# Routing through PSUM, fewer warming products, a weight quarter rounded by Pool, and a shorter combination of experts, in a fused Mamba, attention and mixture-of-experts kernel

**Profiler page.** The page is one execution under the profiler, slowest core; times in us unless marked ns, Lnnn a source line. Parts: engine busy times, 40 slices in busy tenths (PEclk is TensorE's granted clock), DMA queues, the critical chain, the costliest instruction groups (busy, mean ns, idle before and its releaser), DMA issues.

```text
span 132.1 us, 2155 instructions; the slowest of 8 cores (130.7 to 132.2 us)
## 1 busy us (share of the span) xinstructions
PE 111.4 (84%) x756; PEld 100.6 (76%) x756; DVE 96.5 (73%) x198; ACT 69.2 (52%) x153; POOL 56.3 (43%) x59
## 2 busy tenths in 40 slices
PE   4986987399999999910999999967999899988962
PEld 4975875289999887900799999955897799988961
DVE  2646499996899728699169999886565639969791
ACT  3039789999999541520257672004703666774000
POOL 6205200899969936999000299803111000074000
PEclk9999999855999999995599999999999999999998
DMA  3893077999797000000039900000000018950001
GB/s 82 152 243 148 10 156 268 243 283 290 119 216 309 20 0 0 0 0 0 2 126 173 234 27 0 5 2 0 0 0 0 0 24 206 169 164 0 5 0 40
DMA packets 4490, 12.28 MB, mean 93 GB/s; under 512 B 782, under 2 KB 2304, under 8 KB 3968
## 3 DMA queue, kind: packets, MB, share of 16 engines
q1 hardware_dynamic: 4336, 12.12, 36.3%
q10 hardware_dynamic: 144, 0.03, 0.2%
HBM read 11.96 MB, written 0.18 MB: 92 GB/s over the span
## 4 chain that ended last, share of the span: by engine, by line
PE 55%; DVE 17%; ACT 7%; DMA 7%; issue 6%; POOL 5%; SPq 1%; DVEq 0%; POOLq 0%; ACTq 0%
PE ps L963 12%; DMA wt_rem<-wt 6%; PE ps L1004 5%; PE ps L882 5%; PE ps L949 5%; PE ps L1005 4%; PE ps L1009 4%; DVE spread_w L770 4%; PE ps L877 2%; PE ps L876 2%; PE ps L875 2%; PE ps L1051 2%; DVE ps L806 2%; ACT dA_space L454 2%; PE ps L1131 2%
## 5 line engine op out<-in xcount | busy, mean ns | idle before, releaser
L780 DVE TENSOR_TENSOR ps<-sg,ps 128x512 f32<-128x512 f32 x22 | 15.3, 694 | 8.6 <-PE ps L1009 6.8
L368 POOL TENSOR_TENSOR sg<-sg,wt_rem 128x512 f32<-128x512 f32 x6 | 7.7, 1291 | 30.0 <-DMA wt_rem<-wt 16.9
L708 DVE TENSOR_TENSOR_SCAN st<-dA_space,ps 128x512 f32<-128x512 f32 x15 | 17.6, 1207 | 1.9 <-PE ps L949 1.0
L346 POOL TENSOR_TENSOR st<-st,c_rows 128x512 f32<-128x512 f32 x15 | 18.5, 1284 | 0.0
L963 PE MATMUL ps<-st,ident 128*128 128x256 f32 x64 | 17.4, 420 | 1.3 <-POOL st L346 1.3
L507 ACT ACTIVATE sg<-ps 128x512 f32<-128x512 f32 x22 | 12.9, 596 | 7.3 <-PE ps L1009 7.2
L524 ACT CAST inner_parts<-ps 128x512 fp32r<-128x512 f32 x22 | 12.8, 583 | 5.4 <-DVE ps L780 5.4
L963 PEld LDWEIGHTS ps<-st,ident 128*128 128x128 f32 x64 | 13.0, 214 | 3.2 <-POOL st L346 1.5
L784 DVE TENSOR_TENSOR inner_parts<-ps,inner_parts 128x512 fp32r<-128x512 f32 x22 | 15.1, 684 | 0.1
L454 ACT ACTIVATE dA_space<-delta,A 128x255 f32<-128x255 f32 x32 | 14.2, 502 | 0.6 <-DVE delta L660 0.6
L882 PE MATMUL ps<-ident 128*128 128x128 f32 x82 | 12.0, 302 | 2.5 <-POOL ident L317 2.0
(11 more groups left out here) (184 smaller groups left out, 258.4 us busy)
## 6 DMA issues: line engine op xcount, KB each, us to landing
wt_all<-wt SPq DMA_DIRECT2D x2, 1024.0 KB, 9.7
up_raw<-up_w SPq DMA_DIRECT2D x2, 704.0 KB, 14.8
down<-down_w SPq DMA_DIRECT2D x1, 1408.0 KB, 22.2
wt_rem<-wt SPq DMA_DIRECT2D x4, 288.0 KB, 4.1
c_rows<-bc SPq DMA_DIRECT2D x2, 512.0 KB, 7.7
c_rows<-bc SPq DMA_DIRECT2D x1, 1024.0 KB, 12.7
gate_raw<-gate_w SPq DMA_DIRECT2D x2, 352.0 KB, 6.9
gate_raw<-gate_w SPq DMA_DIRECT2D x1, 704.0 KB, 8.3
```

The source lines that it names most:

```text
L346: nc.gpsimd.tensor_tensor(st[:, n % NST], st[:, n % NST], row, ALU.mult).then_inc(s["m_mulp"], 1)
L708: nc.vector.tensor_tensor_scan(out=out, data0=dA[:, n % NDA].rearrange(flat), data1=bank(2 + n % 4), initial=0.0, op0=ALU.mult, op1=ALU.ad ...
L780: nc.vector.tensor_tensor(two(u_bank(j)), sg[:, j], two(u_bank(j)), ALU.mult).then_inc(s["f_in"], 1)
```

**Old kernel.**

| what | us |
|---|---|
| time, median of 3 runs (133.91 to 134.17) | 133.96 |
| the profiled execution's own time | 133.99 |
| its span, slowest core (cores 130.7 to 132.2) | 132.2 |
| PE / DVE / ACT / POOL busy in the page (span 132.1) | 111.4 / 96.5 / 69.2 / 56.3 |
| TensorE busy from 57 to 62 us | 0.00 |
| granted clock of TensorE, 53 to 57 / 57 to 62 / 62 to 65 us | 1.00 / 0.63 / 0.50 |
| longest wait of TensorE from 55 to 80 us: L1051 on `spread_w` of L770 | 6.0 |
| POOL L346, one multiply of a state by its C row | 1.28 |
| DVE L770 in the second layer, 4 instructions in the chain of waits | 0.88 |
| DVE L816, adding the two halves of `acc`, first / second layer | 0.42 / 0.43 |
| start of the first `total` (L820), first / second layer | 88.13 / 128.53 |

**Task.**

```python
x = x + mamba(layernorm(x), ...)       # scan over 256 steps: 256 channels, 16 states
x = x + moe(layernorm(x), ...)         # first mixture of experts
x = x + gated_attention(layernorm(x), ...)
x = x + moe(layernorm(x), ...)         # second, with the same weights

def moe(x, router_w, w_gate, w_up, w_down):         # 8 experts, 352 inner columns
    probs = softmax(x @ router_w)
    top_vals, top_idx = top_k(probs, 2)
    weights = top_vals / sum(top_vals, axis=-1)
    for e in range(8):
        w_e = sum(weights * (top_idx == e), axis=-1)
        inter = (x @ w_up[e]) * silu(x @ w_gate[e])
        out = out + w_e[:, None] * (inter @ w_down[e])
```

**Patch.** Five things change. (1) The routing compares the indices with the expert numbers by one tensor_tensor whose output and first input lie in PSUM, and multiplies by the weights in a second one that reads PSUM; the copy `idxf` goes. The expert numbers are copied to PSUM once, after both residual matmuls of the first normalization. (2) The head has 2 and 1 warming products where it had 4 and 7, the last of them now behind `rstd`, and 2 new ones after the transposes. (3) The second quarter of the gate weights is rounded by Pool as soon as it has landed, and subtracted there at once. ScalarE rounds the other quarters, the two later ones after states 4 and 7. Pool takes `up_low(1)` ahead of the `rstd` powers. (4) The shares of the experts are added each right after it is weighted. (5) `acc[:, 1]` is added to the residual by TensorE, not to `acc[:, 0]` by VectorE.

```diff
-GATE_AT = (2, 4, 7)
+GATE_AT = (4, 7)
-WARM = {"scan": 6, "stats": 4, "power": 7, "norm0": 5, "norm1": 1, "norm2": 5}
+WARM = {"scan": 6, "stats": 2, "power": 1, "norm0": 5, "norm1": 1, "norm2": 5}
...
             gate_low(0)
-            pool.wait_ge(s["m_dx"], 1)
+            pool.wait_ge(s["d_gate1"], 16)
+            nc.gpsimd.tensor_copy(gate_hi[:, halves(1, 4)], gate_raw[:, halves(1, 4)]).then_inc(s["w_ghp"], 1)
             gate_low(1)
...
             up_low(0)
+            up_low(1)
             for c in range(NC):
                 norm_pow(0, c)
-            up_low(1)
...
-                nc.vector.tensor_copy(idxf[:], idx8[:, :, 0:2]).then_inc(s["r_if"], 1)
-                dve.wait_ge(s["r_if"], q + 1)
+                expert = bank(X_BANKS[1])[:, experts_at].unsqueeze(1).unsqueeze(1).broadcast_to([P, NC, 2, NE])
+                index = idx8[:, :, 0:2].unsqueeze(3).broadcast_to([P, NC, 2, NE])
+                chosen = bank(X_BANKS[1])[:, chosen_at].rearrange("p (c k e) -> p c k e", c=NC, k=2)
+                nc.vector.tensor_tensor(chosen, expert, index, ALU.is_equal).then_inc(s["r_sp"], 1)
+                dve.wait_ge(s["r_sp"], q + 1)
                 dve.wait_ge(s["r_w2"], q + 1)
-                for c in range(NC):
-                    for k in range(2):
-                        ins = nc.vector.tensor_scalar(spread_w[:, c, k], iota8[:], idxf[:, c, k:k + 1], w2[:, c, k:k + 1],
-                                                      ALU.is_equal, ALU.mult)
-                ins.then_inc(s["r_w"], 1)
+                each = w2[:].unsqueeze(3).broadcast_to([P, NC, 2, NE])
+                nc.vector.tensor_tensor(spread_w[:], chosen, each, ALU.mult).then_inc(s["r_w"], 1)
...
                 for i in range(PAIRS):
                     weigh_shares(q, i)
-                    if i > 1:
-                        add_shares(q, i - 1)
-                add_shares(q, PAIRS - 1)
+                    if i:
+                        add_shares(q, i)
                 dve.wait_ge(s["f_ac"], (PAIRS - 1) * (q + 1))
-                nc.vector.tensor_tensor(acc[:, 0], acc[:, 0], acc[:, 1], ALU.add).then_inc(s["f_fo"], 1)
-                dve.wait_ge(s["f_fo"], q + 1)
                 dve.wait_ge(s["f_dn"], ND * (q + 1))
...
                 keep_x(c)
+            dve.wait_ge(s["w_io8"], 1)
+            dve.wait_ge(s["n_rx"], NC)
+            nc.vector.tensor_copy(bank(X_BANKS[1])[:, experts_at], iota8[:]).then_inc(s["w_iop"], 1)
             experts(0)
...
-            pe.wait_ge(s["m_var"], 1)
+            pe.wait_ge(s["m_rstd"], 1)
             warm(5, WARM["power"])
             for c in range(NC):
                 pe.wait_ge(s["m_xm"], c + 1)
                 nc.tensor.transpose(bank(c)[:, 0:P], xn[:, c, :], ident[:]).then_inc(s["m_xt"], 1)
+            warm(5, 2)
...
+                pe.wait_ge(s["f_ac"], (PAIRS - 1) * (q + 1))
+                for c in range(NC):
+                    nc.tensor.matmul(x_bank(c), acc[:, 1, chunk(c)], ident[:], start=False, stop=False)
```

More of the change, by code:

```diff
@@ L72 @@
  d_b d_c0 d_c1 d_c2 d_wd d_wr d_wb d_out
- w_zero w_ident w_iota w_io8 w_one w_edge w_row w_cum w_cbias w_A w_gh w_gl w_uh w_ul w_rh w_rl w_vh w_vl w_dh w_dl w_q
+ w_zero w_ident w_iota w_io8 w_iop w_one w_edge w_row w_cum w_cbias w_A w_gh w_ghp w_gl w_uh w_ul w_rh w_rl w_vh w_vl w_dh w_dl w_q
  m_st m_ag m_var m_rstd m_xm m_xt m_xc m_ph m_tap m_tapa m_tapp m_h m_pg m_g m_xp m_xe m_dt m_abs m_e m_neg m_na m_v m_p m_ln m_delta
  m_dx m_dxp m_t m_brow m_brow2 m_xet m_btok m_dxt m_dxT m_diag m_dbxd m_dh m_dA m_dbx m_scan m_mulp m_mulv m_sum m_y m_yg m_out m_bs
- n_xc n_st n_ag n_var n_rstd n_xm n_xt n_hi n_lo
- r_lg r_sum r_top r_ix r_if r_half r_th r_w2 r_w
- f_G f_U f_sg f_in f_ih f_il f_wT f_wt f_rw f_dn f_tm f_ac f_fo f_to f_y
+ n_xc n_rx n_st n_ag n_var n_rstd n_xm n_xt n_hi n_lo
+ r_lg r_sum r_top r_ix r_sp r_half r_th r_w2 r_w
+ f_G f_U f_sg f_in f_ih f_il f_wT f_wt f_rw f_dn f_tm f_ac f_to f_y
  a_xt a_pb a_b a_q a_k a_pu a_u a_pv a_v a_sc a_rl a_sq a_av a_ua a_wo a_bs
@@ L153, in build @@
         w2 = sb("w2", [P, NC, 2])
-        idxf = sb("idxf", [P, NC, 2])
         spread_w = sb("spread_w", [P, NC, 2, NE])
@@ L221, in turned @@
             return bank((5, 1)[c] if l == 1 else 4 + c)[:, 0:P]
+        experts_at = slice(256, 256 + NE)
+        chosen_at = slice(288, 288 + NC * 2 * NE)
         def shares_bank():
@@ L305, in gate_low @@
             def gate_low(k):
-                pool.wait_ge(s["w_gh"], k + 1)
+                pool.wait_ge(s["w_ghp"], 1) if k == 1 else pool.wait_ge(s["w_gh"], max(k, 1))
                 cols = halves(k, 4)
@@ L477, in _ @@
                 if n in GATE_AT:
-                    gate_high(1 + GATE_AT.index(n))
+                    gate_high(2 + GATE_AT.index(n))
                 if n == 0:
@@ L763, in route @@
                 dve.wait_ge(s["r_ix"], NC * (q + 1))
-                dve.wait_ge(s["w_io8"], 1)
-                nc.vector.tensor_copy(idxf[:], idx8[:, :, 0:2]).then_inc(s["r_if"], 1)
-                dve.wait_ge(s["r_if"], q + 1)
-                dve.wait_ge(s["r_w2"], q + 1)
-                for c in range(NC):
-                    for k in range(2):
-                        ins = nc.vector.tensor_scalar(spread_w[:, c, k], iota8[:], idxf[:, c, k:k + 1], w2[:, c, k:k + 1],
-                                                      ALU.is_equal, ALU.mult)
-                ins.then_inc(s["r_w"], 1)
+                dve.wait_ge(s["w_iop"], 1)
+                expert = bank(X_BANKS[1])[:, experts_at].unsqueeze(1).unsqueeze(1).broadcast_to([P, NC, 2, NE])
[3 more added lines that the diff above has]
+                dve.wait_ge(s["r_sp"], q + 1)
+                dve.wait_ge(s["r_w2"], q + 1)
+                each = w2[:].unsqueeze(3).broadcast_to([P, NC, 2, NE])
+                nc.vector.tensor_tensor(spread_w[:], chosen, each, ALU.mult).then_inc(s["r_w"], 1)
             def inner_step(q, j):
@@ L994, in residual @@
                 pe.wait_ge(s["n_xc"], NC * l + c + 1)
-                nc.tensor.matmul(x_bank(c), ident[:], X[:, c, :], start=True, stop=False)
+                nc.tensor.matmul(x_bank(c), ident[:], X[:, c, :], start=True, stop=False).then_inc(s["n_rx"], 1)
             def columns(j, k):
```

**Effect.**

| | before | after |
|---|---|---|
| time, median us | 133.94 (133.47 to 134.17, 4 runs) | 122.55 (121.92 to 123.22, 4 runs) |
| profiled span, slowest core | 132.2 | 120.5 |
| PE / DVE / ACT / POOL busy, core 5 | 112.1 / 96.5 / 69.1 / 56.4 | 108.7 / 88.5 / 68.5 / 57.4 |

A forecast was written before the change was run, and what follows sets the result against it. Nearly all changes were taken to lie on the chain that sets the end: 1.8 + 1.6 + 5.5 + 2.3 + 0.3 + 0.8 = 12.3 us, taken as 11.6, giving 122.4 us, range 120.3 to 125.4.

The forecast's parts named there:

- The first routing and the clock behind it: First layer's routing: TensorE's 6.0 us wait goes, 5.5 us net; without the idle stretch at half clock, 2.3 us come back.
- Routing instructions with a PSUM operand would not wait for Pool: First routing: two instructions with a PSUM operand, like one that took 0.28 us beside Pool, done near 56.3 us.
- The head: Start of the kernel: with eight fewer warming products ahead, transposes follow the data at about 6.7 us, saving 1.8 us.
- the slower outcome: PSUM copy and routing instructions still wait for Pool, head projections and states at half clock: about 135.5 us; slower, chance 0.02.
- The states: State stage: Pool, freed of subtracting the second gate quarter there, starts earlier; 1.6 of 3 us counted, VectorE's scans bounding next.
- The second routing and the combinations: Second layer's routing gives 0.3 us; each combination of experts gives 0.4 us, 0.8 in all, the last down product holding `total`.
- The allowance: Whole kernel: 11.6 us taken from a sum of 12.3, since a released stage may run into VectorE in the experts.

The follow-up runs named there:

- the second chip: Chip of two runs: changed kernel with the second gate quarter rounded by ScalarE again, 126.05 us; the same with bias rows first, 126.20 us.

**Why the prediction came out right, and where a step of it missed.**

I had predicted 122.4 us, 11.6 less than before; measured are 122.55, 11.4 less. The main cause is the first routing. Five VectorE instructions of 8 or fewer columns, all operands in SBUF, took 7.26 us there (1.61 for the cast, 5.65 for the other four) because each waited for a Pool instruction to end, and TensorE waited 6.0 us for their table. The routing changed alone made the kernel 8.1 us faster (125.89 us), and the old five instructions with nothing but Pool held still during them took 0.17 and 0.87 us and made it 7.7 us faster.

- **The first routing and the clock behind it.** I had counted 5.5 us net for TensorE's wait, and 2.3 for the half clock at which it resumed. Right in mechanism. The stretch from the first `xn` to the transposes of the routing table is 5.95 us shorter. Behind that the transposes and products took 2.77 us less (17.88 to 15.11), with the granted clock at 1.00 in place of 0.50 to 0.56. So each of the two terms was about 0.45 us too small. The copy of the expert numbers cost little: from the first product to the logits' reduction 1.60 us against 1.36. The Trainium skill (TensorE: Matmul & The Clock Gate, "What's actually happening") ties the clock to how busy TensorE has been recently. The rows agree: TensorE was busy 0.00 us from 57 to 62 and resumed at 0.50, and with that idle stretch gone it ran at 1.00. The falls to 0.81 on the second chip came with TensorE busy throughout, so idle time does not account for every fall.
- **Routing instructions with a PSUM operand would not wait for Pool.** I had argued this from one instruction that took 0.28 us beside Pool, at 52.12 us. That Pool was at work then is seen in the timeline before:

```profile
51.53 1.68 POOL L351 TENSOR_TENSOR up_lo<-up_raw,up_hi 128x704 fp32r<-128x704 f32 x1
```

  It held for both new ones, 0.20 and 0.19 us, and for the copy of the expert numbers, 0.17 us beside Pool. With the same two instructions on SBUF operands, they took 1.38 and 1.59 us: the first ended 0.04 us after Pool's instruction and the second 0.05 us after Pool's next. The Trainium skill (SBUF — State Buffer, "Who interferes with whom") says that VectorE and GpSimd share a pair of SBUF ports, that a VectorE instruction with two SBUF inputs or in a 2-port mode needs it, and that whoever starts first holds it for the whole instruction. The trace agrees, by these ends.
- **The head.** I had counted 1.8 us for transposes that no longer queue behind warming products. Measured 1.72. The head does not run slower for its missing warming products: the first projections take 1.10 us before and after. So the slower outcome that I had named, in which the routing still waits and the head runs at half clock, did not come; its 135.5 us had been worked out from no row.
- **The states.** I had counted 1.6 us for Pool's earlier start on them. This step missed: 0.06 us on the slowest core. The price was well judged for a steady clock: there the place of the gate quarter is worth 1.5 us (28.18 to 26.67 us from the first scan to the first `xn`; 1.2 from the 27.85 of the one core of the kernel before whose clock held), and VectorE's scans did bound the stage next, as Pool then waits for a scan. But I had not looked at what else Pool waits for among the states. The bias rows, queued behind 1.4 MB of up weights, landed too late for a Pool that was now early: it waited 2.44 us on the slowest core, not at all on four others, and the cores that waited were the ones that ended late (119.5 to 120.5 us against 117.6 to 117.9). With the bias rows asked for first the wait was gone on all eight and the kernel took 120.69 us. I also left out what the earlier start does to TensorE's clock in the states. Before the change it fell on seven of eight cores: to 0.76 from 27 to 34 us on the profiled core 5, and further on six others, whose states took 1.2 to 1.4 us longer; after it, it fell on none. So on core 5 the earlier start was worth 2.50 us (29.17 to the 26.67 of the cores that did not wait), and the bias wait of 2.44 took all of it but 0.06.
- **An unseen cost.** Moving `up_low(1)` ahead of the `rstd` powers put a Pool instruction beside a small all-SBUF subtraction of VectorE, in the path to the first statistics: 0.78 us after the change (L752) where it took 0.16 before, and the first `xn` comes 0.55 us later for it. It is the trap that the routing was being freed from.
- **The second routing and the combinations.** I had counted 0.3 us and twice 0.4. Measured 0.44 and 0.36 + 0.40. As I had expected, the last down product then holds `total`, which waits 0.71 and 0.60 us for TensorE.
- **The allowance, and the luck in it.** I took 0.7 us off the sum of 12.3 for stages that would run into VectorE in the experts. Its size was about right, its reason was not: in the second layer the stretch of the products is unchanged (15.05 and 15.04 us). What was lost, 1.5 us, was lost in the states, and the routing and clock terms, each about 0.45 too small, made up for more than half of it. That the total came within 0.2 us is luck to that extent.

**What to carry to other kernels.**

When a VectorE instruction of a few columns takes over a microsecond, compare its end with the end of the Pool instruction beside it, and look for the same instruction where Pool is idle: the ratio (5.65 to 0.88 us here) is the price of the neighbour. An operand in PSUM, or a Pool that starts its long work some us later, takes it away. When an engine is to start earlier, list every wait in its own queue up to the end of the stage, DMA landings among them: the first one that was just met before becomes the new limit, and on eight cores it only has to be late on one.

**What the runs showed of the hardware that was not expected.**

Four all-SBUF instructions in a row did not wait for one Pool instruction together but for one each, as Pool's next instruction was served between them. The four of the kernel before took 1.59, 1.71, 1.31 and 1.31 us, beside these of Pool:

```profile
56.49 1.66 POOL L308 TENSOR_TENSOR gate_lo<-gate_raw,gate_hi 128x704 fp32r<-128x704 f32 x1
58.11 1.66 POOL L351 TENSOR_TENSOR up_lo<-up_raw,up_hi 128x704 fp32r<-128x704 f32 x1
59.74 2.48 POOL L382 TENSOR_TENSOR down_lo<-down,down_hi 128x512 fp32r<-128x512 f32 x2
```

The same 128 KB of bias rows landed early enough on four cores and up to 2.4 us too late on the others of the same run. And one queue of work for TensorE, 21 to 23 matmuls from 20 to 27 us, kept the granted clock at 1.00 on 6 of 16 cores, with TensorE busy for 3.85 to 3.91 us, and saw it fall on 10, a difference of up to 2.3 us in the states. Why those six kept it was not found out. On that second chip the clock also fell to 0.81 in stretches in which TensorE was busy all the time, from 66 and from 110 us on.
